# Two-layer cross-attention kernel: maxima turned in one bf16 pass, output turned by its used columns, first-layer keys spread by small DMAs

### What does this kernel compute?

```python
# x, ctx: (32, 128, 128); 16 heads of 8 columns (H = 16, DK = 8)
def _L0_xattn_ref(q, k, v, Wq, bq, Wk, bk, Wv, bv, Wo, bo):
    qh = (q @ Wq.T + bq).reshape(b, s, H, DK).transpose(0, 2, 1, 3)
    kh = (k @ Wk.T + bk).reshape(b, s, H, DK).transpose(0, 2, 1, 3)
    vh = (v @ Wv.T + bv).reshape(b, s, H, DK).transpose(0, 2, 1, 3)
    scores = jnp.einsum('bhqd,bhkd->bhqk', qh, kh) / jnp.sqrt(jnp.float32(DK))
    attn = jax.nn.softmax(scores, axis=-1)
    out = jnp.einsum('bhqk,bhkd->bhqd', attn, vh)
    return out.transpose(0, 2, 1, 3).reshape(b, s, d) @ Wo.T + bo
...
x = x + L0_xattn(layernorm(x), ctx, ctx)
x = x + L0_ffn(layernorm(x))      # activations quantised by the largest |x| of all 32 batches
x = x + L1_xattn(layernorm(x), ctx, ctx)   # the same attention, masked
x = x + L1_ffn(layernorm(x))      # 16 experts, the best 4, and a shared one
```

### Which lines change?

Three parts, all in the attention. First, the maxima M are written in bf16 and turned by an ordinary product with a bf16 identity, not by an f32 transpose; the identity is loaded early by a transfer of its own. Second, the output of the values' product, which used 9 of every 16 columns, is turned by a product with those 72 columns of the f32 identity for each half, so that it lies dense in the bank. Third, from the third group (c = 2) on, KD is no longer made by VectorE: SyncE copies the keys of each head onto their 8 rows by a transfer of its own, 16 in a group, 4 in each step from 4c - 4 to 4c - 1, behind that step's other transfers. The zeros of KD stay from the first two groups. VectorE still spreads groups 0 and 1.

```diff
--- before.py
+++ after.py
@@ -104,6 +104,7 @@
         head_mask = columns[:, 6:6 + HG]
         packedb = sb("packedb", [P, P + 2 * HG * P], BF16)
         identb = packedb[:, 0:P]
+        used_rows = identf.rearrange("p (c j v) -> p c j v", j=2, v=HV)[:, :, :, 0:VW]
         maskS, maskT = packedb[:, P:P + HG * P], packedb[:, P + HG * P:]
         onesf = sb("onesf", [P, P])
         bor = sb("bor", [1, 2, D])
@@ -233,7 +234,7 @@
                 XNT = osb("XNT", [P, 2, CT])
                 PT = osb("PT", [P, 2, NG, HG * S])
                 OT = osb("OT", [P, 2, 2 * S])
-                M = osb("M", [P, 2, H])
+                M = osb("M", [P, 2, H], BF16)
                 MT = osb("MT", [H, 2, S], F16)
                 REC = osb("REC", [P, 2, H])
                 OQ = osb("OQ", [P, 2, D])
@@ -246,6 +247,7 @@
                     cx_in = [sem(f"ctx_loaded{u}") for u in range(2)]
                     st0, agg0, xn1, pstep = sem("stats_in"), sem("moments_in"), sem("x_out_normed"), sem("norm_step")
                     spread, last_root = sem("k_spread"), sem("last_root")
+                    diag = [sem(f"k_diagonal_loaded{u}") for u in range(2)]
                     stored_k = [sem(f"k_stored{u}") for u in range(2)]
                 st1, agg1 = sem(f"stats_out_{t}"), sem(f"moments_out_{t}")
                 xn0, biased = sem(f"x_normed_{t}"), sem(f"x_biased_{t}")
@@ -271,6 +273,13 @@
                 def alive(b):
                     return 0 <= b < nb
 
+                def spread_done(eng, c):
+
+                    if c < 2:
+                        eng.wait_ge(spread, c + 1)
+                    else:
+                        eng.wait_ge(diag[c % 2], 16 * H * (c // 2))
+
                 def late(s):
 
                     return not first and s == nb
@@ -326,6 +335,16 @@
                                 sp.wait_ge(st_mm, ((c - 1) * CB) * NG)
                             for dst, src in q_loads(q_scratch[u], u):
                                 sp.dma_start(dst, src).then_inc(prob_in[u], 16)
+
+                        def spread_k(c, g):
+
+                            u = q_slot(c)
+                            if g == 0:
+                                sp.wait_ge(kept, order[c, K_PIECE] + 1)
+                                sp.wait_ge(s_mm, 2 * (c - 1) * CB)
+                            for h in range(HG):
+                                rows = slice(R * g + DK * h, R * g + DK * (h + 1))
+                                sp.dma_start(KD[rows, u, h, :], HL[rows, u, k_hi, :]).then_inc(diag[u], 16)
 
                         def store_maxima(b):
                             u, tok = q_slot(b // CB), slice(b % CB * S, (b % CB + 1) * S)
@@ -357,6 +376,9 @@
                                 load_q(0)
                             if alive(s - 1):
                                 store_maxima(s - 1)
+                            for c in range(2, chunks + 1 if first else 0):
+                                if 0 <= s - (4 * c - 4) < NG:
+                                    spread_k(c, s - (4 * c - 4))
                             if first and 0 <= s - 8 < len(ffn_loads):
                                 dst, src = ffn_loads[s - 8]
                                 sp.dma_start(dst, src).then_inc(ffn_in, 16)
@@ -365,6 +387,7 @@
                             load_k(chunks)
                             u = q_slot(chunks)
                             sp.wait_ge(prob_in[u], 16 * (NPROB * (chunks // 2) + 1))
+                            spread_done(sp, chunks)
 
                     @block.gpsimd
                     def _(pool):
@@ -499,7 +522,7 @@
                                     nc.tensor.matmul(bank[at + k], identb, maskS, start=True, stop=False)
                             if first and half == 0 and b % CB == 0:
                                 pe.wait_ge(kept, order[c, Q_PIECE] + 1)
-                                pe.wait_ge(spread, c + 1)
+                                spread_done(pe, c)
                             if not first and half == 0 and b % 2 == 0:
                                 pe.wait_ge(kept, 2 + b // 2 + 1)
                             for k in range(2):
@@ -533,7 +556,10 @@
                             wait(pe, normed, b - TL)
                             if first and b == 0:
                                 pe.wait_ge(kept, order[1, V_PIECE] + 1)
-                            nc.tensor.transpose(bank[6][0:H, 0:S], M[:, b % 2, :], identf).then_inc(m_turned, 1)
+                            if first and b == 0:
+                                pe.wait_ge(clips_in, 16 * len(clip_loads))
+                            nc.tensor.matmul(bank[6][0:H, 0:S], M[:, b % 2, :], identb, start=True,
+                                             stop=True).then_inc(m_turned, 1)
 
                         def product_v(b):
 
@@ -559,8 +585,9 @@
                             wait(pe, m_kept, min(b + TL + 1, nb))
                             wait(pe, normed, b)
                             for half in range(2):
-                                ins = nc.tensor.transpose(bank[6][:, half * S:(half + 1) * S],
-                                                          OT[:, b % 2, half * S:(half + 1) * S], identf)
+                                ins = nc.tensor.matmul(bank[6][:, half * NP * VW:(half + 1) * NP * VW],
+                                                       OT[:, b % 2, half * S:(half + 1) * S], used_rows,
+                                                       start=True, stop=True)
                             ins.then_inc(turned, 1)
 
                         def turn_normed(b):
@@ -659,7 +686,7 @@
 
                                     if p == K_PIECE:
                                         act.wait_ge(stored_k[u], 48 * (c // 2))
-                                        act.wait_ge(spread, c - 1)
+                                        spread_done(act, c - 2)
                                     else:
                                         act.wait_ge(stored_q[u], 48 * (c // 2))
                                         act.wait_ge(s_mm, 2 * (c - 1) * CB)
@@ -766,8 +793,6 @@
 
                             u = q_slot(c)
                             dve.wait_ge(kept, order[c, K_PIECE] + 1)
-                            if c >= 2:
-                                dve.wait_ge(s_mm, 2 * (c - 1) * CB)
                             for h in range(HG):
                                 ins = nc.vector.tensor_scalar(KD[:, u, h, :], HL[:, u, k_hi, :], head_mask[:, h:h + 1],
                                                               None, ALU.mult)
@@ -777,7 +802,7 @@
                             dve.wait_ge(turned, b + 1)
 
                             wait(dve, of_turned, b - 1)
-                            out = bank[6][:, 0:2 * S].rearrange("p (h v) -> p h v", v=HV)
+                            out = bank[6][:, 0:H * VW].rearrange("p (h v) -> p h v", v=VW)
                             nc.vector.reciprocal(REC[:, b % 2, :].unsqueeze(2), out[:, :, DK:DK + 1]).then_inc(recd, 1)
                             dve.wait_ge(recd, b + 1)
                             nc.vector.tensor_tensor(OQ[:, b % 2, :].rearrange("p (h d) -> p h d", d=DK), out[:, :, 0:DK],
@@ -860,8 +885,8 @@
                                     normalise_own()
                             if alive(o - 2):
                                 moments_out(o - 2)
-                            for c in range(chunks + 1 if first else 0):
-                                if s == (4 * c - 4 if c > 1 else (-8, TL)[c]):
+                            for c in range(2 if first else 0):
+                                if s == (-8, TL)[c]:
                                     spread_k(c)
                             for c, p in at_step.get(s, []):
                                 if (c, p) in low_order:
@@ -916,9 +941,10 @@
         expd, chain, quantised = sem("clips_exped"), sem("weights_step"), sem("weights_quantised")
         sd_made, w_turned = sem("down_scales_made"), sem("weights_turned")
         packed_loads = [(packed[:, :], consts["packed"]), (bor[:, :, :], w["bo"])]
-        later_loads = [(packedb[:, :], consts["packedb"]), (GW[:, :], w["gate_w"]),
+        later_loads = [(packedb[:, P:], consts["packedb"][:, P:]), (GW[:, :], w["gate_w"]),
                        (EB[:, :], w["expert_bias"].partition_broadcast(P))]
         clip_loads = [(clips[:, n:n + 1], w[name].partition_broadcast(P)) for n, name in enumerate(("clip_x", "clip_down"))]
+        clip_loads.append((identb, consts["packedb"][:, 0:P]))
         whole = sum(rows == P for rows in ROWS)
         ffn_loads = [(WDR[:, :], w["w_down"])]
         for k, name in enumerate(("w_gate", "w_up")):
```

### What did one profiled run look like?

How to read it: one execution, slowest core, us unless ns; L and a number is a source line. 1 busy time by engine, 2 the same in 40 slices (tenths; PEclk the granted TensorE clock), 3 DMA queues, 4 the chain that set the end, 5 groups by cost and what they waited for, 6 DMA issues and landing times. The chain is left out here.

```text
span 323.3 us, 6654 instructions; the slowest of 8 cores (317.4 to 323.4 us)
## 1 busy us (share of the span) xinstructions
PE 272.7 (84%) x2276; PEld 153.6 (48%) x2276; DVE 240.6 (74%) x573; ACT 190.5 (59%) x395; POOL 144.4 (45%) x193
## 2 busy tenths in 40 slices
PE   5797799999999999999979659673899966799995
PEld 4464365655556465555545444222842543344431
DVE  0897888989999898888997846997577243865453
ACT  1262477787777777777778348992025743364442
POOL 8366564881898449751225103643410001044462
PEclk9599789999999999999999756998799995998887
DMA  7946517525563346415101000000011000000000
GB/s 152 250 143 178 150 35 237 156 76 167 158 189 99 105 128 206 132 35 151 48 4 51 3 0 0 0 2 2 0 50 50 3 2 0 0 2 0 0 2 32
DMA packets 24419, 24.24 MB, mean 75 GB/s; under 512 B 3665, under 2 KB 22418, under 8 KB 24002
## 3 DMA queue, kind: packets, MB, share of 16 engines
q1 hardware_dynamic: 23280, 19.62, 22.1%
q0 software_dynamic: 528, 3.34, 2.9%
q10 hardware_dynamic: 578, 0.86, 0.9%
HBM read 16.33 MB, written 7.34 MB: 73 GB/s over the span
## 5 line engine op out<-in xcount | busy, mean ns | idle before, releaser
L793 DVE TENSOR_REDUCE M<-PS 128x8 f32<-128x1024 f32 x72 | 87.4, 1219 | 7.6 <-PE PS L507 5.7
L682 ACT ACTIVATE PT<-PS 128x512 f32<-128x512 f32 x144 | 82.6, 602 | 13.8 <-PE PS L526 13.1
L526 PE MATMUL PS<-QDW,KPB 97*128 97x512 f16 x144 | 55.0, 391 | 2.8 <-DMA QDW<-MT 2.1
L550 PE MATMUL PS<-PT,VR 128*25 128x128 f32 x1152 | 39.4, 278 | 0.0
L550 PEld LDWEIGHTS PS<-PT,VR 128*25 128x25 f32 x1152 | 29.3, 104 | 6.9 <-issue 3.4
L507 PE MATMUL PS<-KD,HL 32*128 32x512 f16 x144 | 28.7, 390 | 3.9 <-DVE KD L772 2.1
L1397 POOL TENSOR_TENSOR HLE<-HE,HH 128x512 f16<-128x512 f32 x15 | 17.3, 1155 | 32.7 <-ACT HH L1484 32.6
L693 ACT COPY OT<-PS 128x256 f32<-128x256 f32 x36 | 13.4, 372 | 23.8 <-PE PS L550 23.8
L385 POOL TENSOR_TENSOR NWT<-MV,CONST 128x4 f32<-128x4 f32 x14 | 2.8, 201 | 53.3 <-DVE MV L755 27.3
L526 PEld LDWEIGHTS PS<-QDW,KPB 97*128 97x128 f16 x144 | 13.3, 97 | 26.2 <-issue 16.0
L947 PE MATMUL PS<-onesf 128*128 128x128 f32 x132 | 23.5, 333 | 1.8 <-DVE onesf L935 1.1
(11 more groups left out here) (221 smaller groups left out, 611.8 us busy)
## 6 DMA issues: line engine op xcount, KB each, us to landing
k_scratch<-HL SPq DMA_DIRECT2D x27, 128.0 KB, 2.7
KPB<-k_scratch SPq DMA_DIRECT2D x9, 384.0 KB
q_scratch<-HL SPq DMA_DIRECT2D x27, 128.0 KB, 2.9
QDW<-q_scratch SPq DMA_DIRECT2D x36, 96.0 KB
w_raw<-in_w POOLq DMA_DIRECT2D x3, 1024.0 KB, 6.0
CX<-in_ctxT SPq DMA_DIRECT2D x9, 256.0 KB, 3.3
X<-in_x SPq DMA_DIRECT2D x8, 256.0 KB, 7.8
packed<-in_packed ACTq DMA_DIRECT2D x1, 581.0 KB
```

What stands on the lines that cost most here:

```text
L526: nc.tensor.matmul(bank[2 + g % 2], KP[u][0:MROW + 1, g, tok], QD[u][0:MROW + 1, g, :, tok], start=first, stop=True).then_inc(st_mm, 1)
L550: ins = nc.tensor.matmul(bank[4][32 * c:32 * c + VS, half * S:(half + 1) * S], values[:, start:start + VS], PT[:, b % 2, n // HG, n % HG * ...
L682: nc.scalar.activation(PT[:, b % 2, g, :], bank[2 + g % 2], ACT.Exp, scale=SCALE).then_inc(exped, 1)
L793: nc.vector.tensor_reduce(M[:, b % 2, 2 * HG * half:2 * HG * (half + 1)], PS[:, at:at + 1024].rearrange("p (h t) -> p h t", t=S), AX.X, AL ...
```

### What were the times without the change?

| | |
|---|---|
| time before, median of 3 runs | 322.47 us (322.45 to 323.55) |
| span of the profiled execution, slowest core | 323.4 us |
| spans of the 8 cores | 317.4 to 323.4 us |
| PE (TensorE matmul) busy | 272.7 us, 84% |
| DVE (VectorE) busy | 240.6 us, 74% |
| ACT (ScalarE) busy | 190.5 us, 59% |
| POOL (GpSimd) busy | 144.4 us, 45% |

### Faster or slower?

The kernel now needs 11.8% more time.

| | before | after |
|---|---|---|
| median of the runs | 323.01 us (322.45 to 323.56, 4 runs) | 361.78 us (359.81 to 362.50, 4 runs) |
| ratio, 95% interval | | 1.1178 (1.1142 to 1.1214) |
| span of the profiled execution | 323.4 us | 360.7 us |

The change makes the kernel slower by 11.8%, about 38.8 us.

A forecast was written before the change was run, and what follows sets the result against it. VectorE and TensorE, both over 90% busy from 40 to 160 us and waiting for each other, were taken as the bound. Waits 26 + 2, less 3 slack and 5 gains, gave +20 us: 342 us, range 329 to 354.

The forecast's parts named there:

- The wait for the keys: Between key load and a group's first scores, SyncE's queue needs 9.5 us; TensorE stands some 4.4 us at six groups, 26 us.
- such loads: Loads of later weights in SyncE's queue add 1 to 2 us to two of the six waits, 2 us in all.
- The size of an issue: SyncE's queue issues in order, 0.44 to 0.6 us a transfer; 16 more a group cost 8 us.
- The clock: TensorE's stops were priced at some 4.4 us each; the sum had no term for a slower clock behind them.
- The slack: About 0.4 us of the added waiting hides in slack in each group, 3 us in all.
- The gains: VectorE's queue without the spread and the faster turn of the maxima together save about 5 us.
- Relief of VectorE: The spread, 1.11 us once a group, leaves VectorE; TensorE leaves room for 0.3 to 0.4 us, 2.5 us in seven groups.
- The new turns: The maxima's turn gains 3 us over 32 steps; the output's turn gains nothing, perhaps a small loss.
- The turn of the maxima: Behind VectorE's division, 270 ns; at one pass it falls by about 0.1 us in each of 32 steps, 3 us.
- the turn of the output: It moves 72 instead of 128 columns, in two passes with twice the weight loads: no gain, perhaps a small loss.

### Why was the prediction right in its direction and too small in its size?

**The main cause.** The first-layer keys are spread by 16 small transfers a group of four steps, all issued by SyncE, one after the other, at 0.68 us each. Eight of them stand between the load of the keys' operand, which itself waits, and the scores that need the spread: 5.4 us of issue in a stretch that had been 5.1 us long and already held 3.2 us of other issues. TensorE waits 5.0 to 5.9 us in each of six groups, 31.7 us, and runs at half clock behind each wait. With the transfers gone and VectorE's spread back, the two other parts of the change kept, the kernel took 322.93 us (ratio to before 0.9955) against 361.78 us (1.1178): the transfers are the whole loss. With half of them it took 344.8 us; with all of them at half the bytes, 360.8 us; and in the changed kernel the DMA engines are 6% busy while the last four of a group are issued. By steps, against the kernel that nobody spreads keys in (ratio 0.9917): the step that ends with the wait takes 9.38 us in one group and not 4.86, the one behind it 6.16 and not 4.23. In all six groups together the first are 28.9 us longer (58.0 and 29.1), the second 13.1 (38.5 and 25.4). That is 42.0 us on one core of each kernel, where the whole kernels differ by 40.7 by their ratios.

**The wait for the keys: right in its place and mechanism.** The prediction named the stretch of 5.1 us from the key load to the group's first scores, and said that the queue would have 9.5 us of work in it. It took 10.3 us from the key load to the scores in a group without other loads and 11.2 us in one with them; for such loads the prediction had added 1 to 2 us in two groups.

**The size of an issue: too small.** Four small transfers were put at 2 us, from neighbours of 0.44 to 0.6 us each; they take 2.67 to 2.75. This is 1.4 us a group. Against it the last transfers were ready sooner: from the end of the last issue to the scores 2.2 us were forecast and 1.4 passed. The waits came to 31.7 us where 28 were forecast.

**The clock: left out of the sum.** This is the step that failed most. The sum priced a stop of TensorE at its own length. In fact the granted clock falls from 1.00 to 0.50 during the stop and stays there for most of the next step, which takes 5.8 to 7.1 us in the six groups and not 4.2, with 0.61 us for a product of 512 columns and not 0.39. With 20 idle products ahead of each wait the kernel took 355.19 us, 7.4 us less by the ratios. In four of the six groups the clock then stayed at 1.00, and that step took 4.48 us. In the other two it fell all the same, and the step took 6.0 us. The steps behind the waits came to 30.0 us and not 38.5; 3.5 us of this were lost again in the steps that end with the wait (61.5 and not 58.0). In five of the six groups the query stores held the queue for 2.4 to 3.3 us and not 1.8, for a reason that stays open. So 7.4 us is what this kernel won, not all that the slow clock costs: six steps of 4.48 us would be 11.7 us less than the 38.5. The Trainium skill, "TensorE: Matmul & The Clock Gate", under "What's actually happening", says that the slow clock is the default and that activity releases it; the trace agrees in the main, with 0.50 behind each long stop and 1.00 with the filler in four groups of six.

**The slack: right.** 0.4 us a group was to hide in slack. In one group TensorE's wait of 5.00 us made its step only 9.38 - 4.86 = 4.52 us longer; in all six, 31.7 us of waits made the steps 28.9 us longer.

**The gains: one term right by the group's length, half in the other.** Relief of VectorE was put at 0.3 to 0.4 us a group. With nobody spreading, a group took 18.22 us and not 18.59 with VectorE's spread: 0.37. That is 2.6 us in seven groups, but the whole kernels differ by only 1.2 us, with intervals that overlap. The new turns were put at 3 us; with them alone the kernel gained 0.45%, 1.5 us, 0.16 us a group. The turn of the maxima fell by only 53 ns (270 to 217), and the turn of the output, which was called free or slightly worse, keeps TensorE 4.7 us longer from 40 to 160 us (14.6 and not 9.9 us busy). Which of the two turns holds the gain at 1.5 us was not separated; no kernel had one without the other.

**The sum again.** Forecast was 28 - 3 - 5 = 20 us. Measured terms: waits 31.7, slack 2.9, the slow steps behind the waits 13.1, gains 2.7 (323.0 us times 1 - 0.9917, from the kernel that nobody spreads keys in). 31.7 - 2.9 + 13.1 - 2.7 = 39.2 us, where 38.8 were measured. Of the 19.2 us that the forecast lacks, 13.1 are the slow steps, most of them the clock's, 3.7 the longer waits, 2.3 the gains and 0.1 the slack.

**The place is not the only fault.** With all 16 transfers moved ahead of that stretch the wait for the keys vanished, but the kernel took 346.78 us: the transposed scores then waited 23.3 us for the row of maxima that shares the queue. 16 issues of 0.68 us on top of the 8.5 us that the queue had are 19.4 us, more than the 18.6 us of a group, and the queue also stood about 1.4 us for the query stores to land. In that kernel it took 21.5 us a group. The prediction had the 16 issues and their 8 us, but used them only for one stretch and did not add up the queue. The Trainium skill, "DMA: Bandwidth & Descriptors", under "Issuing engines are not separate DMA queues", says that starting transfers on several engines saves only the issue time, "which is usually small relative to the DMA itself". Here the issue of a small transfer was not small: 0.68 us, beside 1.4 us from the end of the last issue to the scores that wait for it, and 10.9 us a group. Whether another engine's queue would carry them was not tried.

### What carries over to other kernels?

Before work moves from an engine to transfers, add up the issuing queue as an engine: number of transfers times the issue time of one like it, for a whole period, and again for the stretch between the last wait of the queue and the first user. The number counted here, not the bytes: 16 transfers of 8 KB replaced four vector instructions of 1.1 us together. And where the forecast has TensorE stop for several microseconds, add the slower clock behind it to the sum. Here the step behind a stop of 5.0 to 5.9 us took 1.6 to 2.9 us more, 2.2 on average.

### What did the runs show of the hardware that was not expected?

- A transfer from 8 partitions to 8 partitions mostly takes SyncE's queue 0.66 to 0.69 us to issue, with 8 KB and with 4 KB alike (2.67 to 2.75 us for four in the rows shown). Four loads of the query operand with 96 KB each take 1.74 us together, 0.44 us each, and the key load with 384 KB takes 0.32 us. The small ones are dearer to issue than either.
- The length of TensorE's wait alone doesn't tell whether its clock falls. In the kernel with half the transfers these two were seen (TensorE's timeline, the wait in brackets):

```profile
57.02 0.61 PE L530 MATMUL PS<-KD,HL 32*128 32x512 f16 x2 [2.29 <-DMA KD<-HL]
```

```profile
125.58 0.39 PE L530 MATMUL PS<-KD,HL 32*128 32x512 f16 x2 [2.33 <-DMA KD<-HL]
```

A wait of 2.29 us is followed by scores of 0.61 us, half clock, and a step of 7.21 us; one of 2.33 us by scores of 0.39 us, full clock, and a step of 4.48 us. The first scores alone don't tell it either: in the same kernel scores behind a wait of 4.11 us took 0.39 us, but the granted clock was 0.73 in the next microsecond (104 to 105) and 0.50 in the two behind it, and the step took 6.04 us. What makes the difference was not settled.
